# Stage 0 of a graph-polynomial kernel: a first load in two parts, the first block's high part by VectorE from PSUM, and passes in another order

**Trace summary.** The page is one execution under the profiler, slowest core; times in us unless marked ns, Lnnn a source line. Parts: engine busy times, 40 slices in busy tenths (PEclk is TensorE's granted clock), DMA queues, the critical chain, the costliest instruction groups (busy, mean ns, idle before and its releaser), DMA issues.

```text
span 238.4 us, 3414 instructions
## 1 busy us (share of the span) xinstructions
PE 233.1 (98%) x1194; PEld 198.0 (83%) x1194; DVE 190.2 (80%) x319; ACT 90.7 (38%) x192; POOL 68.0 (29%) x75
## 2 busy tenths in 40 slices
PE   6999999999999999999999999999999999999995
PEld 6888888878898889889889888988988988886794
DVE  1597979999925979978879979969987997939585
ACT  3796795395518026043426226224222622020000
POOL 3000005610023700000000681465167055452642
PEclk9999999999999999999999999999999999999999
DMA  5988804653992833999547302101000000000010
GB/s 186 423 323 302 185 22 131 163 100 110 344 340 79 240 123 95 298 259 270 108 138 190 59 22 78 15 22 33 0 22 16 7 10 19 14 11 11 21 66 20
DMA packets 23703, 29.06 MB, mean 122 GB/s; under 512 B 14635, under 2 KB 19042, under 8 KB 23690
## 3 DMA queue, kind: packets, MB, share of 16 engines
q1 hardware_dynamic: 22170, 27.11, 38.7%
q0 software_dynamic: 1520, 1.79, 3.0%
HBM read 28.18 MB, written 0.71 MB: 121 GB/s over the span
## 4 chain that ended last, share of the span: by engine, by line
PE 93%; DVE 2%; DMA 2%; ACT 1%; issue 1%; SPq 0%; DVEq 0%; ACTq 0%
PE U L1031 28%; PE U L1032 28%; PE U L1033 28%; PE U L1027 3%; PE U L1026 3%; DMA row_stage<-in_adj_dram 2%; PE T L1005 1%; DVE A_lo L674 1%; PE U L1105 1%; ACT A_hi L488 1%; ACT prod L568 1%; PE U L1013 1%; PE U L1018 1%; PE U L1014 1%; DVE y_out L885 0%
## 5 line engine op out<-in xcount | busy, mean ns | idle before, releaser
L1031 PE MATMUL U<-A_hi,L_lo 128*128 128x512 f32 (+5 forms) x331 | 119.9, 363 | 0.2 <-ACT prod L568 0.2
L1032 PE MATMUL U<-A_lo,L_hi 128*128 128x512 f32 (+5 forms) x331 | 119.6, 362 | 0.0
L1033 PE MATMUL U<-A_hi,L_hi 128*128 128x512 f32 (+5 forms) x331 | 119.6, 362 | 0.0
L1031 PEld LDWEIGHTS U<-A_hi,L_lo 128*128 128x128 f32 (+1 forms) x331 | 60.7, 183 | 10.7 <-ACT prod L568 0.4
L1032 PEld LDWEIGHTS U<-A_lo,L_hi 128*128 128x128 f32 (+1 forms) x331 | 60.6, 183 | 10.1
L1033 PEld LDWEIGHTS U<-A_hi,L_hi 128*128 128x128 f32 (+1 forms) x331 | 60.5, 183 | 10.2
L461 POOL DMA_INDIRECT scrap<-g_scratch,scrap x24 | 26.4, 1102 | 87.5 <-DVE scrap L906 78.6
L506 ACT ACTIVATE LT<-LT,s 128x128 f32<-128x128 f32 x80 | 24.3, 389 | 35.8 <-DVE LT L723 35.8
L461 POOL DMA_INDIRECT h<-g_scratch,scrap x20 | 23.5, 1175 | 14.5 <-DVE scrap L906 9.6
L568 ACT ACTIVATE prod<-U 128x1354 f32<-128x1354 f32 (+1 forms) x10 | 13.0, 1298 | 36.2 <-PE U L1027 29.0
L827 DVE CUSTOM_DVE_ANT_0 prod<-prod,vec_bc 128x1354 f32<-128x1354 f32 (+1 forms) x15 | 23.3, 1554 | 2.2 <-DMA prod<-in_adj_dram 1.6
(11 more groups left out here) (153 smaller groups left out, 186.8 us busy)
## 6 DMA issues: line engine op xcount, KB each, us to landing
prod<-in_adj_dram SPq DMA_DIRECT2D x19, 677.0 KB, 5.5
row_stage<-in_adj_dram SPq DMA_DIRECT2D x32, 160.0 KB, 4.7
vec_bc<-vec_scratch SPq DMA_DIRECT2D x3, 677.0 KB, 3.9
row_stage<-in_adj_dram SPq DMA_DIRECT2D x2, 677.0 KB, 5.1
V<-in_adj_dram SPq DMA_DIRECT2D x2, 677.0 KB
prod<-in_adj_dram SPq DMA_DIRECT2D x2, 338.5 KB
row_stage<-in_adj_dram SPq DMA_DIRECT2D x32, 16.0 KB
scrap<-g_scratch,scrap POOLq DMA_INDIRECT x24, 2.4
```

The lines of the kernel that those rows point to most:

```text
L1031: mm.matmul(o, lo, A_hi[:, k, c0:c1], start=(k == 0), stop=False)
L1032: mm.matmul(o, hi, A_lo[:, k, c0:c1], start=False, stop=False)
L1033: return mm.matmul(o, hi, A_hi[:, k, c0:c1], start=False, stop=False)
```

**Timings so far.**

- median of 3 runs: 240.23 us
- the profiled execution's own time: 240.17 us
- its span in the profile: 238.4 us
- TensorE matmul busy: 233.1 us, 98%
- VectorE busy: 190.2 us, 80%
- ScalarE busy: 90.7 us, 38%
- GpSimd busy: 68.0 us, 29%
- chain that ended last: TensorE 93%, VectorE 2%, DMA 2%, ScalarE 1%
- granted TensorE clock: 9 of 9 tenths in all 40 slices

**Computes.**

```python
def _laplacian(A):
    d = jnp.sum(A, axis=-1)
    dinv = 1.0 / jnp.sqrt(d)
    return A * dinv[:, None] * dinv[None, :]

def _poly(A, theta):                      # theta has 2 entries
    t = jax.nn.sigmoid(theta)
    P = jnp.eye(A.shape[-1]); seg = P
    for i in range(theta.shape[0]):
        seg = seg @ A
        P = P + seg * t[i]
    return P

# x: 1354 x 64, adj: 1354 x 1354, W: 64 x 64
h = jnp.maximum(_layernorm(x, axis=-1), 0.0)
S = _laplacian(_poly(_laplacian(adj), theta))
rank = jnp.argsort(jnp.argsort(-S, axis=-1), axis=-1)
S = S * jnp.where(rank < 4, 1.0, 0.0)     # the 4 largest of each row
out = x + ((S @ h) @ W.T + b)
```

**Patch.**

- Row 0 of adj is loaded as columns 0 to 805 and 806 to 1353, and ScalarE sums and rounds it in the same two parts; VectorE adds the two sums in the same instruction that multiplies by 1/t1, and one reciprocal gives s.
- The diagonal block of rows 0 and 1 gets its high part by one VectorE instruction that reads T, scales it, adds t0 on the diagonal and rounds.
- ScalarE makes every other L_hi directly from T, ahead of the scaled fp32 block, where before the fp32 block came first and was then rounded.
- TensorE takes for blocks 1 to 8 hi x hi of both row tiles, then lo x hi of both, then hi x lo of both (L's part first); block 0 goes pass by pass in an order of its own. The transposes of rows 1 for blocks 0 to 3 stand behind the first pass; those of blocks 2 and 6 stand behind the second pass of both row tiles (before: behind all three passes of row tile 0). Blocks 9 and 10 are taken together, first for row tile 0 and then for row tile 1.
- VectorE makes the first low part of row tile 2 ahead of the first product with the vector, where before it came behind it.
- The relu of h moves from an instruction of GpSimd to ScalarE's copy of h^T.

The core of the diff:

```diff
-            def load_head(m):
-
-                sp.dma_start(row_stage[:, m, 0:N], full_tiles(adj)[:, m, :]).then_inc(stage_in[m], 16)
+            def load_head(m, c0, c1, signal):
+
+                sp.dma_start(row_stage[:, m, c0:c1], full_tiles(adj)[:, m, c0:c1]).then_inc(signal, 16)
...
-            load_head(0)
-            load_head(1)
+            load_head(0, 0, SPLIT, first_cols_in)
+            load_head(0, SPLIT, N, stage_in[0])
+            load_head(1, 0, N, stage_in[1])
...
-            nc.gpsimd.tensor_scalar(xc, xc, 0.0, None, ALU.max).then_inc(ln_step, 1)
...
+            def first_row_sum():
+                act.wait_ge(first_cols_in, 16)
+                nc.scalar.activation(A_hi[:, 0, 0:SPLIT], row_stage[:, 0, 0:SPLIT], ACT.Copy,
+                                     accum_out=deg_begun[:, :]).then_inc(sum_begun, 1)
+                act.wait_ge(stage_in[0], stage_count(0))
+                nc.scalar.activation(A_hi[:, 0, SPLIT:N], row_stage[:, 0, SPLIT:N], ACT.Copy,
+                                     accum_out=deg[:, 0:1]).then_inc(deg_ready, 1)
...
-            def head_scale(k, m0, m1):
+            def head_block(k, m0, high_to):
 
                 kr = lanes(k)
-                nc.scalar.activation(head_LT[0:kr, k % 4, m0:m1, :], T[0:kr, m0:m1, (k % 4) * P:(k % 4 + 1) * P],
+                turned = T[0:kr, :, (k % 4) * P:(k % 4 + 1) * P]
+                if k == 1:
+                    act.wait_ge(own_scaled, 1)
+                nc.scalar.activation(L_hi[0:kr, m0:high_to, k * P:(k + 1) * P], turned[:, m0:high_to, :],
+                                     ACT.Copy, scale=s[0:kr, k:k + 1]).then_inc(hd_Lhi, 1)
+                if k == 1:
+                    act.wait_ge(own_high, 2)
+                nc.scalar.activation(head_LT[0:kr, k % 4, m0:HEAD, :], turned[:, m0:HEAD, :],
                                      ACT.Copy, scale=s[0:kr, k:k + 1]).then_inc(hd_scaled, 1)
-
-            def head_high(k, m0, m1, count):
-                act.wait_ge(hd_scaled, count)
-                kr = lanes(k)
-                nc.scalar.activation(L_hi[0:kr, m0:m1, k * P:(k + 1) * P], head_LT[0:kr, k % 4, m0:m1, :],
-                                     ACT.Copy).then_inc(hd_Lhi, 1)
...
-            row_sum(0)
-            act.wait_ge(T_made, 1)
+            first_row_sum()
+            row_sum(1)
+            act.wait_ge(T_made, 2)
             act.wait_ge(s_ready, 1)
-            head_scale(0, 0, 1)
-            act.wait_ge(T_made, 2)
-            head_scale(0, 1, 2)
-            act.wait_ge(hd_diag, 1)
-            head_high(0, 0, 1, 1)
-            head_high(0, 1, 2, 2)
-            row_sum(1)
+            head_block(0, 1, 2)
             act.wait_ge(s_ready, 2)
-            head_scale(1, 0, 2)
-            act.wait_ge(hd_diag, 2)
-            head_high(1, 0, 2, 3)
+            head_block(1, 0, 1)
...
-            nc.scalar.activation(hT, hT_ps, ACT.Copy).then_inc(hT_copied, 1)
+            nc.scalar.activation(hT, hT_ps, ACT.Relu).then_inc(hT_copied, 1)
...
-                v.reciprocal(rdeg[:, k:k + 1], deg[:, k:k + 1]).then_inc(rdeg_ready, 1)
-                dve.wait_ge(rdeg_ready, k + 1)
-                v.tensor_scalar(s[:, k:k + 1], rdeg[:, k:k + 1], t[:, 1:2], None, ALU.mult).then_inc(s_ready, 1)
-
-            def head_diagonal(k, count):
-                dve.wait_ge(hd_scaled, count)
+                if k == 0:
+                    dve.wait_ge(sum_begun, 1)
+                    v.tensor_scalar(s_inv[:, 0:1], deg[:, 0:1], deg_begun[:, :], t_inv[:, 1:2],
+                                    ALU.add, ALU.mult).then_inc(s_inv_ready, 1)
+                else:
+                    v.tensor_scalar(s_inv[:, k:k + 1], deg[:, k:k + 1], t_inv[:, 1:2], None,
+                                    ALU.mult).then_inc(s_inv_ready, 1)
+                dve.wait_ge(s_inv_ready, k + 1)
+                v.reciprocal(s[:, k:k + 1], s_inv[:, k:k + 1]).then_inc(s_ready, 1)
+
+            def own_block_high(k):
+
+                dve.wait_ge(T_made, k + 1)
+                dve.wait_ge(s_ready, k + 1)
+                if k == 1:
+                    dve.wait_ge(hd_scaled, 1)
+                v.scalar_tensor_tensor(L_hi[:, k, k * P:(k + 1) * P], T[:, k, k * P:(k + 1) * P], s[:, k:k + 1],
+                                       t0_ident[:, :], ALU.mult, ALU.add).then_inc(own_high, 1)
+
+            def first_block():
+
+                own_block_high(0)
+                v.scalar_tensor_tensor(head_LT[:, 0, 0, :], T[:, 0, 0:P], s[:, 0:1], t0_ident[:, :],
+                                       ALU.mult, ALU.add).then_inc(own_scaled, 1)
+                dve.wait_ge(own_high, 1)
+                dve.wait_ge(own_scaled, 1)
+                v.tensor_tensor(L_lo[:, 0, 0:P], head_LT[:, 0, 0, :], L_hi[:, 0, 0:P].bitcast(f32),
+                                ALU.subtract).then_inc(hd_Llo, 1)
+
+            def head_diagonal(k):
...
-            head_diagonal(0, 1)
+            first_block()
+            v.tensor_scalar(deg[:, 0:1], deg[:, 0:1], deg_begun[:, :], None, ALU.add).then_inc(deg_whole, 1)
             low(0)
-            head_low(0, 0, 1, 1)
-            head_low(0, 1, 2, 2)
+            head_low(0, 1, 2)
             scale_of(1)
-            head_diagonal(1, 3)
-            head_low(1, 0, 2, 3)
+            own_block_high(1)
+            head_diagonal(1)
+            head_low(1, 0, 2)
...
+            low_L2(0)
             times_vector(0, yv, 0, 1)
-            low_L2(0)
...
-                    hi, lo = L_hi[:, m, P:2 * P], L_lo[:, m, P:2 * P]
                     for c0, c1 in CH:
-                        mm.matmul(U[m][:, c0:c1], lo, A_hi[:, 1, c0:c1], start=False, stop=False)
-                        mm.matmul(U[m][:, c0:c1], hi, A_hi[:, 1, c0:c1], start=False, stop=False)
+                        mm.matmul(U[m][:, c0:c1], L_hi[:, m, P:2 * P], A_hi[:, 1, c0:c1], start=False, stop=False)
+                pe.wait_ge(hd_Llo, 3)
+                for m in range(HEAD):
+                    for c0, c1 in CH:
+                        mm.matmul(U[m][:, c0:c1], L_lo[:, m, P:2 * P], A_hi[:, 1, c0:c1], start=False, stop=False)
...
-            keep_busy(8)
-            for m, busy in enumerate((4, 3)):
-                pe.wait_ge(stage_in[m], stage_count(m))
-                transpose_piece(m, BLK[0], m).then_inc(T_made, 1)
-                keep_busy(busy)
+            keep_busy(9)
+            pe.wait_ge(first_cols_in, 16)
+            pe.wait_ge(stage_in[0], stage_count(0))
+            transpose_piece(0, BLK[0], 0).then_inc(T_made, 1)
+            keep_busy(3)
+
+            def one_pass(m, stationary, moving, start=False):
+                for c0, c1 in CH:
+                    mm.matmul(U[m][:, c0:c1], stationary[:, m, 0:P], moving[:, 0, c0:c1], start=start, stop=False)
 
             def first_block():
 
-                hi, lo = L_hi[:, 0, 0:P], L_lo[:, 0, 0:P]
                 pe.wait_ge(deg_ready, 1)
+                pe.wait_ge(own_high, 1)
+                one_pass(0, L_hi, A_hi, start=True)
+                pe.wait_ge(stage_in[1], stage_count(1))
+                transpose_piece(1, BLK[0], 1).then_inc(T_made, 1)
+                pe.wait_ge(hd_Llo, 1)
+                one_pass(0, L_lo, A_hi)
                 pe.wait_ge(hd_Lhi, 1)
-                for c0, c1 in CH:
-                    mm.matmul(U[0][:, c0:c1], hi, A_hi[:, 0, c0:c1], start=True, stop=False)
+                one_pass(1, L_hi, A_hi, start=True)
                 pe.wait_ge(lo_ready, 1)
-                for c0, c1 in CH:
-                    mm.matmul(U[0][:, c0:c1], hi, A_lo[:, 0, c0:c1], start=False, stop=False)
-                pe.wait_ge(hd_Llo, 1)
-                for c0, c1 in CH:
-                    mm.matmul(U[0][:, c0:c1], lo, A_hi[:, 0, c0:c1], start=False, stop=False)
-
-
-            for k in range(NT):
-                if k == 1:
-                    pe.wait_ge(hd_Llo, 3)
-                    block_one()
-                    continue
-                if k:
-                    pe.wait_ge(lo_ready, lo_count(k))
-                for m in range(HEAD):
-                    if k == 0 and m == 1:
-                        pe.wait_ge(hd_Llo, 2)
-                    elif k == 0:
-                        pass
-                    elif m == 0:
-                        pe.wait_ge(hd_Llo, k + 2 if k < MIX else NB + 1)
-                    if (k, m) == (0, 0):
-                        first_block()
-                    else:
+                one_pass(0, L_hi, A_lo)
+                pe.wait_ge(hd_Llo, 2)
+                one_pass(1, L_lo, A_hi)
+                one_pass(1, L_hi, A_lo)
...
+            def head_step(k):
+
+                def one(stationary, moving):
+                    for m in range(HEAD):
                         for c0, c1 in CH:
-                            ins = three_passes(m, k, c0, c1, P)
-                    if k == NT - 1:
-                        ins.then_inc(U_done, 1)
-                    if k in (2, 6) and m == 0:
```

(81 more changed lines are left out.)

**Effect.** The kernel needs nearly the same time, 0.17% more.

The kernel after takes 240.62 us (median of 14 runs, 240.40 to 240.98), the kernel before, in runs beside it, 240.17 us (240.03 to 240.49): ratio 1.0017, 95% interval 1.0010 to 1.0025.

The account below looks back on a forecast made before the run. The prediction took TensorE, busy 98% of the span, as the bound, so only an earlier first matmul of the next stage counted. Its sum was 240.23 - 0.4 = 239.8 us, range 239.1 to 240.2.

Parts of the forecast that it names:

- The start: Start of stage 0: TensorE's first product moves from 8.97 to about 7.9 us, block 2 begins about 1.0 us earlier.
- The loss at the boundary: End of stage 0: the microsecond is mostly lost waiting for ScalarE's late copy of U0; TensorE idles some 0.8 us.
- freeing U0 sooner: End of stage 0: doesn't help, since ScalarE comes late to its copy of U0, behind VectorE's turning of tile 2.
- The front gains about 0.4 us: End of stage 0: work up to row tile 2's first matmul, at 51.32 us before, comes about 0.4 us earlier.
- The chain ahead of VectorE: Stage 0: block 2's transposes delay ScalarE's row sum 5, which frees row 10's slot; moving them gains about 0.4 us.
- the 0.6 us that I took off: Stage 0: transposes move 1.0 us forward, but standing behind two full passes of both tiles puts them 0.6 us back.
- The other side: First chunk, block 4: late split load and VectorE's two vector products hold TensorE; 0.5 us lost, 240.75 us; slower 0.1.

**Why the prediction was wrong.**

I forecast 239.8 us with a range of 239.1 to 240.2; the kernel takes 240.62 us. The main cause of the outcome is the smallest part of the change, the relu taken from GpSimd. Moved alone in the kernel before it makes 241.22 us of 240.11; put back in the kernel after it makes 239.34 us of 240.62. The rest of the change is worth 0.77 us (240.11 - 239.34), and this part costs more than that, in two ways: it lets a GpSimd instruction collide with one of VectorE on the path, and it makes the program's end longer.

- **The start.** I said that the first product moves from 8.97 to about 7.9 us and block 2 begins 1.0 us earlier. In the trace they are at 8.08 us and 0.79 us earlier (16.14 and 16.93 us). The mechanism held, the size was a little high in this execution: ScalarE began with the first columns at 5.30 us, in other profiles with the same start at 4.92 to 5.15 us, with the first product at 7.70 to 7.93 us.
- **The loss at the boundary.** I said that most of the microsecond gained at the start is lost to ScalarE's copy of U0, which comes late behind VectorE's work for row tile 2, and put TensorE's idle time there at 0.8 us. The copy is what TensorE waits for, 1.47 us in place of 0.16 us. But this is mostly the collision told next: with the max back in GpSimd TensorE idled 0.51 us and resumed at 50.57 us, 0.75 us ahead of the kernel before, so without it most of the microsecond is kept. Nor was ScalarE alone in holding the copy in the kernel before: the last product of U0 ended only 0.03 us ahead of it (49.94 and 49.97 us), and the copy began 1.28 us behind VectorE's diagonal add, where it is 1.16 us in the other kernels. So freeing U0 sooner, which I said doesn't help, could have been worth up to 0.12 us, an estimate from these distances.
- **The step that failed: "The front gains about 0.4 us".** The sum had no term for the relu: the step followed TensorE's transposes and ScalarE's row sums and went from there straight to TensorE's first matmul of row tile 2, and it put at nothing, without a reason, what the removal of the max, the relu's instruction on GpSimd, does to the instructions behind it. VectorE did reach its work on the last blocks of stage 0 0.33 us earlier. But the max had stood between GpSimd's square and its bias add. Without it the bias add starts at 40.97 us and not at 43.45, beside the second of two VectorE instructions that mix the last two blocks of L, which grows from 0.99 to 1.93 us. Of this 0.94 us, 0.87 us reaches TensorE: from the start of the two mixing instructions to TensorE's first matmul of row tile 2 it is 11.97 us, and 11.10 us with the max put back. So the front lost instead of gaining, and TensorE resumed at 51.69 us in this execution (51.61 us in a second one, 51.31 and 51.23 us in two variants with the same collision), where I had said 50.9. Making the bias add wait until VectorE is through, with the relu still on ScalarE, gives 239.05 us.
- **What the port explains.** The Trainium skill, in SBUF — State Buffer, section SBUF: two separate sides, says of the port pair that GpSimd and VectorE share that it is an exclusive lock, which a VectorE instruction with two SBUF inputs needs when a GpSimd instruction that reads SBUF is running. The traces agree for GpSimd's two-input instructions of 128x704: in the kernel after, VectorE's low part and both mixing instructions ended 0.28 us behind the end of the one beside them. They agree only in part for the max: beside it the mixing instruction took 0.99 us, twice its 0.47 us alone, but it ended at 42.5 us while the max ran until 43.46 us; here the measurement decides.
- **The chain ahead of VectorE.** I let the 0.4 us come from TensorE's transposes by way of ScalarE's row sums. The transposes for blocks 4 to 7 moved by 0.19 us, which is 0.79 us less the 0.6 us that I took off, and the last row sum by 0.21 us. This link is looser than I took it: with the relu moved alone in the kernel before, the transposes stayed (18.79 and 18.80 us) and that row sum, which waits for a load, came 0.34 us earlier (29.46 and 29.80 us).
- **The term that was missing.** The program's end takes 0.38 us longer: GpSimd's last two semaphore instructions stand 0.46 us apart and not 0.08, in the kernels where it runs two instructions less. Two idle instructions put back bring 240.74 us down to 240.41 us on the same chip, and the two stand 0.08 us apart again. Undoing the relu part undoes both, 0.87 + 0.38 = 1.25 us, against 1.28 us measured.
- **The other side.** I gave the strongest way to a slower kernel as a late split load and the two vector products between the low parts of row tile 2, 240.75 us. The number came close by luck, the cause did not: with the first low part put back behind the first vector product the kernel takes 240.69 us, ScalarE had the first columns at 5.30 us, 0.45 us before it had the whole row in the kernel before (5.75 us), and TensorE shows no wait in row tile 2 behind its first matmul.

Sum for the kernel after: 0.87 us for the collision and 0.38 us for the close, less the 0.77 us that the rest of the change gains, is 0.48 us; 0.45 us was measured. What makes GpSimd's closing step depend on its count of instructions isn't settled: 127 gave 0.08 us between the last two, 125 gave 0.46, and 126 (the bias add made to wait) gave 0.09 but a first one 0.14 us later. That the count is the cause, and not where the instructions lie, isn't shown.

**What to carry to other kernels.**

Taking an instruction from an engine that has time to spare isn't always free: here what stood behind it on that engine slid forward, onto a VectorE instruction that then took twice as long. So look at what VectorE runs at the place where each two-input GpSimd instruction will lie, and put a wait in front of it where that is on the path. When an early part of a chain gains, follow the chain to the engine that lets TensorE go on and add each engine that works beside it there. Differences under half a microsecond should be looked for behind the last instruction too, in the close of the program.

**What the runs showed of the hardware.**

- A VectorE instruction with two SBUF inputs of 94x256 fp32 took 0.47 us alone, 0.99 us beside a one-input GpSimd instruction (the max, 128x704) and 1.93 us beside a two-input one (the bias add, 128x704), 0.28 us behind whose end it ended. A stream transpose of 128x1280 took 2.56 to 2.58 us alone and 2.57 to 2.60 us beside the same bias add, so in this kernel the bias add costs VectorE next to nothing under it.
- The diagonal add on VectorE (128x128, two SBUF inputs) shows the same a second time on the path: 0.25 us alone, with the bias add made to wait, and 1.20 us before and 1.14 us after beside GpSimd's two-input product for h, 0.15 us behind whose end it ended.
- With two GpSimd instructions less the close of the program was 0.38 us longer, in all four profiles that have 125 of them and in neither of the two kernels with the max; with two memsets of one column added it was 2.0 us again.
